# Eight embedding tables looked up by one-hot matmuls instead of seven

**Profile.** How to read it: one execution, slowest core, us unless ns; L and a number is a source line. 1 busy time by engine, 2 the same in 40 slices (tenths; PEclk the granted TensorE clock), 3 DMA queues, 4 the chain that set the end, 5 groups by cost and what they waited for, 6 DMA issues and landing times.

```text
span 142.4 us, 1795 instructions
## 1 busy us (share of the span) xinstructions
PE 105.3 (74%) x629; PEld 90.1 (63%) x629; DVE 72.7 (51%) x145; ACT 61.6 (43%) x100; POOL 83.9 (59%) x88
## 2 busy tenths in 40 slices
PE   7599994929996991977895787787498679479600
PEld 7568882627884991756894556777375669378400
DVE  5599978465893467526256425353512515650300
ACT  3183893919996473432154423144302314322100
POOL 7398878878788777877777777777776000000000
PEclk9977999999999999599999999999658999959995
DMA  2999999999111221212483211653221000000000
GB/s 69 277 267 284 270 253 330 244 266 292 43 50 45 58 68 47 55 37 55 50 39 77 58 39 55 50 41 75 56 53 43 18 0 5 0 0 0 0 0 0
DMA packets 7624, 13.06 MB, mean 92 GB/s; under 512 B 2840, under 2 KB 4120, under 8 KB 7616
## 3 DMA queue, kind: packets, MB, share of 16 engines
q1 hardware_dynamic: 4640, 7.91, 20.9%
q0 software_dynamic: 2432, 4.99, 18.1%
q10 hardware_dynamic: 544, 0.05, 0.4%
HBM read 12.94 MB, written 0.00 MB: 91 GB/s over the span
## 4 chain that ended last, share of the span: by engine, by line
PE 47%; POOL 13%; ACT 10%; DVE 10%; DMA 8%; issue 6%; DVEq 0%; ACTq 0%
PE ps_g L444 21%; POOL rows L361 13%; PE ps_h L479 9%; DVE zb L583 5%; PE ps_h L508 5%; DMA rows<-tbl,ids_sb 4%; DMA ids_sb<-ids 3%; PE ps_t L455 3%; PE ps_h L470 3%; ACT feat L636 2%; PE ps_t L427 2%; PE ps_t L495 2%; ACT feat L370 2%; ACT h L714 2%; DVE zc L588 1%
## 5 line engine op out<-in xcount | busy, mean ns | idle before, releaser
L361 POOL DMA_INDIRECT rows<-tbl,ids_sb x76 | 81.2, 1068 | 24.8 <-issue 21.9
L444 PE MATMUL ps_g<-feat 128*128 128x104 f32 x256 | 29.9, 275 | 4.8 <-DVE feat L370 2.8
L444 PEld LDWEIGHTS ps_g<-feat 128*128 128x128 f32 x256 | 29.1, 192 | 5.8 <-ACT feat L370 4.2
L413 PE MATMUL ps_g<-onehot,table_hi 125*128 125x512 f32 x58 | 23.1, 424 | 1.9 <-DVE onehot L534 1.9
L534 DVE TENSOR_SCALAR onehot<-ids_bc,row_ids 125x512 fp32r<-125x512 int32 x51 | 21.0, 480 | 3.2 <-DMA ids_bc<-ids_by_table 3.1
L386 DVE COPY gram<-ps_g 27x208 f32<-27x208 f32 x32 | 12.0, 376 | 20.4 <-PE ps_g L444 20.2
L370 ACT COPY feat<-ps_t 128x512 f32<-128x512 f32 (+1 forms) x15 | 15.3, 1023 | 15.7 <-PE ps_t L427 15.6
L413 PE MATMUL ps_g<-onehot,table_lo 125*128 125x512 f32 x58 | 21.7, 400 | 0.0
L386 ACT COPY gram<-ps_g 27x208 f32<-27x208 f32 x32 | 10.3, 322 | 20.0 <-PE ps_g L444 19.8
L427 PE MATMUL ps_t<-ident,rows 128*128 128x128 f32 x80 | 12.0, 277 | 9.0 <-DMA rows<-tbl,ids_sb 7.2
L427 PEld LDWEIGHTS ps_t<-ident,rows 128*128 128x128 f32 x80 | 9.1, 141 | 11.6 <-DMA rows<-tbl,ids_sb 9.0
(11 more groups left out here) (71 smaller groups left out, 116.1 us busy)
## 6 DMA issues: line engine op xcount, KB each, us to landing
table<-tbl SPq DMA_DIRECT2D x6, 448.0 KB
ids_bc<-ids_by_table SPq DMA_DIRECT2D x7, 256.0 KB, 7.9
rows<-tbl,ids_sb POOLq DMA_INDIRECT x76, 2.8
w1z_sb<-w1z SPq DMA_DIRECT2D x2, 512.0 KB, 9.2
table<-tbl SPq DMA_DIRECT2D x2, 280.0 KB
w_sb<-w SPq DMA_DIRECT2D x1, 512.0 KB, 9.5
table<-tbl SPq DMA_DIRECT2D x6, 52.0 KB
rows<-dense SPq DMA_DIRECT2D x4, 64.0 KB
```

Of the source, the lines that this page charges most:

```text
L361: pool.indirect_dma_start(out=rows[:, t % 2, s, :], out_offset=None, in_=gathered_tables[s - 1], in_offset=bass.IndirectOffsetOnAxis(ap=id ...
L413: mm = pe.matmul(ps_g[:, k % 4, :], (table_hi, table_lo)[part][0:n, k % TABLES, i * D:(i + 1) * D], onehot[0:n, chunk(k, i) % RING, :], st ...
L444: last = pe.matmul(ps_g[:, 2 * (n % 2) + q // BANK_QUADS, at:at + QROW], feat[:, t, b:b + QUAD, :].rearrange("p b f -> p (b f)"), feat[:, ...
```

**Starting point.**

| | before |
|---|---|
| median of 3 runs | 144.58 us (143.05 to 146.99) |
| the profiled execution's own time | 144.25 us |
| its span | 142.4 us |
| PE busy | 105.3 us (74%), 629 instructions |
| DVE busy | 72.7 us (51%), 145 instructions |
| ACT busy | 61.6 us (43%), 100 instructions |
| POOL busy | 83.9 us (59%), 88 instructions |
| queue of direct loads (q1) | 7.91 MB |
| queue of gathers (q0) | 4.99 MB |

**Reference program.**

```python
e = jnp.stack([tbl_0[ids[:, 0]], ..., tbl_25[ids[:, 25]]], axis=1)
T = jnp.concatenate([r_dense[:, None, :], e], axis=1)
Z = jnp.einsum('bnd,bmd->bnm', T, T)
iu0, iu1 = jnp.triu_indices(27, k=1)
h = jnp.concatenate([Z[:, iu0, iu1], r_dense], axis=1)
h = jnp.maximum(h @ W_top1 + b_top1, 0.0)
h = jnp.maximum(h @ W_top2 + b_top2, 0.0)
y = h @ W_top3
```

**Change tried.** One constant goes from 7 to 8. The tables are sorted by their rows, and the first `PICKED` of them are looked up. So table 1, with 1250 rows, moves from the gathered tables to the looked-up ones. There it is the second of eight (0, 1, 8, 10, 13, 14, 16, 25), behind table 0, which has 1250 rows as well; the others have 1000. Eighteen tables stay gathered. With the dense row that is nineteen slots in five groups, the last group with three slots instead of four (in the last tile, it is split into two and one instead of three and one). The number of features stays 27, so the products and the layers keep their shapes.

```diff
-PICKED = 7
+PICKED = 8
...
     picked = sorted(by_size[:PICKED])
     by_gather = sorted(by_size[PICKED:])
     table_of_slot = [None] + by_gather + picked
```

**Estimate beforehand.** The prediction took TensorE's ordered lookups to bound the phase before tile 0's products, and later a chain of TensorE, VectorE and ScalarE per tile. 3.7 + 0.3 - 0.4 - 0.7 - 0.2 = +2.7 us gave 147.3 us, range 145.2 to 149.3.

**After the run.** Run time went up by 3.9%.

| | before | after |
|---|---|---|
| median of the first comparison (4 runs each) | 144.54 us (143.05 to 146.99) | 148.44 us (148.00 to 150.98) |
| ratio | | 1.039, 95% interval 1.031 to 1.047 |
| median of all executions of this study | 144.58 us (59 runs, 140.52 to 147.90) | 148.44 us (8 runs, 147.59 to 151.22) |
| the profiled execution's own time | 144.25 us | 148.00 us |
| its span | 142.4 us | 146.2 us |

The change makes the kernel slower, by 3.9 us (2.7%) as the medians have it. The ratio is taken over the fast executions of each kernel alone and comes out larger than that of the medians (1.027), so the size of the slowdown is known only as 2.7% to about 4%; in what follows it is told by the medians. When the unchanged kernel was compared with itself in this way, its ratio was 1.006 (0.993 to 1.020).

A forecast was written before the change was run, and what follows sets the result against it.

The forecast's parts named there:

- 3.7 us of added matmuls: End of TensorE's lookups before tile 0's products: the eighth lookup's sixteen matmuls, spaced as earlier ones, cost 3.7 us.
- 0.3 us of added loads: Loading phase with full queues: the extra 0.9 MB of tables and ids may cost 0.3 us.
- 1.3 us given back later: Savings subtracted: 0.4 us from two tail copies, 0.7 us from gathers running ahead, 0.2 us from transposes.
- within 2%: Whole kernel: its time stays within 2% of 144.58 us; chance 0.47.
- slower by over 2%: Whole kernel: it becomes slower than 144.58 us by over 2%; chance 0.48.
- That VectorE and ScalarE would keep up: Added lookup: VectorE and ScalarE, 51% and 43% busy, should keep up with TensorE.
- the second table's two further chunks: Second lookup: they fall ahead of TensorE's 31 us wait and are hidden, provided gathered rows land no later.
- The smaller copies: Tail copies of tiles 1 and 2: one slot fewer gives back 0.2 us each.
- The 0.73 us that TensorE lost ahead of tile 3: Loss at 95.42 us, before tile 3's first transposes: should vanish as four fewer gathers let the gathers run ahead.
- The forecast's way to no slowdown: 31 us wait: later weights queue behind the eighth table, rows land 2.8 us sooner, kernel takes 144.5 us; no separate chance.

**Why the prediction was right on the side and too small.**

The forecast was +2.7 us (147.3 us, 1.9%) as the sum of 3.7 us of added matmuls and 0.3 us of added loads, less 1.3 us given back later. The kernel took 148.44 us, 3.9 us above 144.54 us by the medians, with a ratio of 1.039 (1.031 to 1.047). The time is inside the forecast range of 145.2 to 149.3 us, but "within 2%" and "slower by over 2%" were given nearly equal chances, and that was too mild.

**The main cause: the eighth lookup stands in the line ahead of the first products.** With one more lookup at the end of TensorE's order, its sixteen matmuls lie between the last transposes of tile 0 and the first product. That stretch was 5.53 us in both profiles of the kernel before, and 8.93, 8.92 and 8.93 us in the two profiles of the changed kernel and in the one whose eighth table wasn't loaded. This is 3.4 us of the 3.9. With one gather less per tile, as in the changed kernel, but without the eighth lookup, the stretch was 5.29 us in two kernels; so the lookup costs 3.6 us, and the smaller last group gives back 0.2 us of it. The forecast had 3.7 us for the matmuls. With the eighth load taken out and its compute left in, the kernel took 148.70 us; with both out, 145.28 us. So this step of the prediction held.

**That VectorE and ScalarE would keep up** was argued from their 51% and 43% of busy time over the whole span, which says nothing of this stretch. It came out so, but narrowly, and that was luck: with seven of the sixteen matmuls left out (1.6 us) the stretch shortened by 0.4 us only, since ScalarE's one-hots, casts and copies filled it; with two casts moved out of the way as well it shortened by another 1.0 us. In the kernel before, ScalarE's queue already ended this stretch, and in the changed one TensorE ended it with ScalarE idle for 0.21 us.

**The step that failed: the extra loads were put at 0.3 us, and the larger second table at nothing.** The prediction held the second table's two further chunks to be hidden ahead of a wait, "provided the gathered rows land no later". With the eighth lookup and load both out, a table of 1250 rows in second place made 145.28 us (ratio 1.014, 1.007 to 1.021), and the seven old tables made 143.75 us (ratio 1.001, 0.995 to 1.007): 1.5 us for one table that is a quarter larger, in place of 0.3 us. The two kernels ran side by side, but their intervals meet, so the 1.5 us is a rough figure. It isn't the clock of some executions alone: a straight line of time against each execution's granted clock, through all kernels of this study, leaves an estimated 1.3 us between the two.

What makes that cost is open. In the two profiles 0.8 us of it lie ahead of the first product: the rows of the fourth group ended TensorE's wait at 37.02 us with the larger table and at 36.23 us without it, and the products began at 46.45 and 45.69 us. That fits a late landing of gathered rows, in a phase in which the DMA engines are busy nine tenths of the time. But the unchanged kernel started the same group at 35.47 us in one profile and at 38.06 us in the other, so one pair of profiles shows no cause, and the bytes and the four matmuls weren't separated. A page of the Trainium skill ("DMA: Bandwidth & Descriptors", Queues, rings and completion order) says that each DMA engine takes its queues in turn, a packet at a time; by that rule more direct loads slow the gathers beside them. No run here shows the turns themselves. What the profiles do show of the eighth table's own load is that the last group waited for rows in two of the six kernels and repeats that load it (1.47 and 1.02 us) and in none of the five that don't.

**The 1.3 us given back were too much.** The smaller copies came as forecast, 0.72 us instead of 0.93 us, twice. The 0.73 us that TensorE lost ahead of tile 3 were gone, and they were gone too in the kernel with one gather less and nothing else, where the products of tile 2, just ahead of that gap, began at nearly the same time as in the kernel before (90.05 and 89.85 us), which fits the forecast. But they were also gone in the second profile of the unchanged kernel, where the chain came there 3.6 us later: a gap of one execution was read as a property of the kernel. The kernel with one gather less and nothing else, 143.75 us beside 144.41 us, gives the whole of it: 0.7 us, and by the ratio not told from nothing.

Step by step, by medians: one gather less per tile -0.8 us (144.58 to 143.75), the larger second table +1.5 us (to 145.28), the eighth load and lookup +3.2 us (to 148.44). The forecast had -1.3, +0.3 and +3.7. The last step joins executions that did not run side by side, and each step is uncertain by some tenths of a us or more.

**The forecast's way to no slowdown**, that rows awaited at 31 us would come 2.8 us sooner because the later weights are loaded after the eighth table, did not come about. The later weights' loads were issued at 32.13 us and later instead of 24.78 us and later, and the third group did start without a wait in one profile of the changed kernel, at 30.93 us, but only because TensorE had been held up before it by a low clock; in the other it waited 2.99 us, to 31.40 us.

**What stays open.** With the eighth table loaded and its lookup left out, four executions took 146.40 to 150.92 us, median 149.24 us, though the one profiled, the fastest, had the short stretch of 5.35 us. By 145.28 us for neither, the load alone would cost 4.0 us, and added to the compute it costs nothing that can be seen (148.70 us without, 148.44 us with). The profiled execution shows a wait for rows of 1.02 us at the last group and a granted clock of 0.68 from 25 to 35 us, and no more; the other three weren't profiled. That kernel also makes three engines wait for the unused load, which the changed kernel doesn't do in that form. Whether the load can push the rows or the first products back by some us in such executions wasn't tried further.

**What to carry to other kernels.**

Where an engine works through independent pieces in a fixed order, a piece added at the end costs its whole time on every engine that must finish before the next stage, here 3.6 us for one lookup; look in that stretch at each engine's queue, not at its share of the span, because cutting one engine there (1.6 us of matmuls) gave back only what the next engine allowed (0.4 us). Moving work from gathers to whole-table loads need not be free while the DMA engines are full: here a second table larger by a quarter cost about 1.5 us where nothing had been put down for it, though that its bytes delay the remaining gathers is not shown. And before a gap of 0.7 us in one profile goes into a sum, it is worth a second profile of the same kernel.

**What the runs showed that was not expected.**

The clock of TensorE falls to half in the middle of the lookups, in the unchanged kernel as well. Matmuls of 512 columns started 0.23 us apart and then 0.43 us apart; sixteen of them with their transposes took 4.2 us at full clock, and 5.5 us or more where part of them ran at the lower. The granted clock from 25 to 35 us was 1.00 in the first profile of before and 0.69 in the second, 0.83 in both of after, and 1.00 in the kernel with one gather less and nothing else. In four profiles the slow matmuls began right after a wait for rows of 2.69 to 3.42 us; a wait of 2.80 us in the first profile of before was followed by full speed, and after one of 3.64 us, with table 1 put last, the matmuls kept full speed for another 1 us. The drops come behind the lookups as well, and not in the same tile each time: twelve matmuls of the first layer took 3.09 us on the chain in one tile of the changed kernel (granted clock 1.00) and 4.36 us in another (0.66). The page "TensorE: Matmul & The Clock Gate" of the Trainium skill (Part 1: The HAM clock gate) gives 426.7 ns from start to start for 512 columns at 1.2 GHz, and names two states of this clock, 1.2 and 2.4 GHz; the spacing of 0.43 us agrees with the lower.

The rows of the third group of transposes, which no kernel here changed in number, let it start anywhere from 30.93 to 33.88 us. This scatter is as large as most of the effects above, and executions of one and the same kernel spread over 7 us (140.52 to 147.90 us).
